# Inverse degree roots on one column, layer-norm statistics in two parts, and a quarter of W2 in another tile

### What does this kernel compute?

```python
def _layernorm(x, axis=-1, eps=1e-05):
    m = jnp.mean(x, axis=axis, keepdims=True)
    v = jnp.var(x, axis=axis, keepdims=True)
    return (x - m) / jnp.sqrt(v + eps)
...
        deg = jax.ops.segment_sum(jnp.ones_like(dst, dtype=x.dtype), dst, num_segments=n)
        dis = jax.lax.rsqrt(jnp.maximum(deg, 1.0))
        norm = (dis[src] * dis[dst])[:, None]
        for l in range(W.shape[0]):
            h = x @ W[l]
            msg = h[src] * norm
            agg = jax.ops.segment_sum(msg, dst, num_segments=n) + b[l]
            x = jax.nn.relu(agg)
...
        # the small network: only these columns of its input change
        out = out.at[..., OUTPUT_LO:OUTPUT_LO + 16].add(2.0 * oh_lo)    # 128 to 143
        out = out.at[..., OUTPUT_HI:OUTPUT_HI + 16].add(2.0 * oh_hi)    # 144 to 159
        out = out.at[..., CARRY].add(carry)                             # 160
...
            def body(acc, params):          # the 16 experts, D = 512, HID = 2048
                w1, bb1, w2, bb2, m = params
                h = jax.nn.gelu(xf @ w1 + bb1, approximate=False)
                y = h @ w2 + bb2
                return (acc + m[:, None] * y, None)
...
    x = x + _L0_gnn_ref(_layernorm(x, axis=-1), edge_index, L0_gnn_W_conv, L0_gnn_b_conv, L0_gnn_W_lin, L0_gnn_b_lin)
    x = x + _L0_ffn_ref(_layernorm(x, axis=-1)[None], L0_ffn_Wa, L0_ffn_ba, L0_ffn_Ws, L0_ffn_bs)[0]
    x = x + _L1_gnn_ref(_layernorm(x, axis=-1), edge_index, L1_gnn_W, L1_gnn_b)
    x = x + _L1_ffn_ref(_layernorm(x, axis=-1)[None], L1_ffn_Wr, L1_ffn_br, L1_ffn_W1, L1_ffn_b1, L1_ffn_W2, L1_ffn_b2)[0]
```

### What does the change do?

It does three things.

- Degrees: the root is taken and inverted on one column of 125 numbers, into dis_c; a matmul of that column against the identity spreads it along the rows in PSUM, and DVE copies it from there. The matmul that spread the degrees themselves is gone, and the scaling of h0 waits for the column instead of the finished block of C.
- Layer norm behind the small network: the statistics of columns 162 to 511, which that network doesn't change, are taken as soon as the sum in xs is there, those of columns 0 to 161 at the place of before, and the aggregation joins the two. ACT copies both halves of y3T, and seven filler matmuls are six.
- Expert weights: the first quarter of tile 2's W2 (1 MB) is loaded into XT, behind the third block of its W1, rather than into the buffer of tile 0. What lay in XT (the gathered rows, the outputs, the selector) moves to chunk 4 of xn, chunk 4 of xs, H, and the end of XT, with waits for the stores that read those chunks.

```diff
         unstep = H[:, 2392:2392 + NC]
-        disr = [H[0:NC, 1512 + b * DW:1512 + (b + 1) * DW] for b in range(2)]
+        disr = H[0:NC, 1512:1512 + NC]
         S = H[:, 0:RING * SW // 2].bitcast(BF16).rearrange("p (r n) -> p r n", r=RING)
...
+        stats2 = H[:, 2000:2000 + NCH * 12].rearrange("p (c s v) -> p c s v", c=NCH, s=2)
+
...
         hTB = FB[:, MH * SA:MH * ROWS].rearrange("p (m s) -> p m s", m=MH)
-        y_sb = [XT[:, 1024 + b * 256:1280 + b * 256] for b in range(2)]
-        y_sbB = XT[:, 384:512]
-        sel = XT[:, 1792:1792 + NCH * SA].rearrange("p (c s) -> p c s", c=NCH)
-        x_row = XT[:, 0:256]
-        x_rowB = XT[0:2 * SB_, 512:768]
+        y_sb = [xs[:, NCH - 1, b * 256:(b + 1) * 256] for b in range(2)]
+        y_sbB = H[:, 2176:2304]
+        sel = XT[:, 2048:2048 + NCH * SA].rearrange("p (c s) -> p c s", c=NCH)
+        x_row = xn[:, NCH - 1, 0:256]
+        x_rowB = xn[0:2 * SB_, NCH - 1, 256:512]
+
+        w2_two = XT[:, 0:HID].rearrange("p (m n) -> p m n", m=4)
...
             first_of_two(2)
+            sp.wait_ge(s_lgT, 2)
+            sp.dma_start(w2_two, W2[2, 0:HID // 2, :].rearrange("(p m) n -> p m n", p=128)[:, 0:4, :]).then_inc(s_w2_two, 16)
             sp.wait_ge(s_xst, 16 * 2 * NCH)
...
                 sp.dma_start(w1_sb[1][:, k, :], W1[bass.ds(e, 1), j * 256:(j + 1) * 256, :].rearrange("a (p r) n -> p (a r) n", r=2)[:, r, :]).then_inc(s_w1[1][j], 16)
-            for q in range(4):
+            for q in range(1, 4):
                 h, r = q // 2, q % 2
...
                 act.wait_ge(s_deg, t + 1)
-                if t >= 2:
-                    act.wait_ge(s_A, t - 1)
-                nc.scalar.activation(disr[t % 2], P[0:NC, 2 * (t % 3) + 1, 128:128 + DW], ACT.Sqrt, bias=ones[0:NC, 0:1]).then_inc(s_sq, 1)
+                nc.scalar.activation(dis_c[0:NC, t:t + 1], P[0:NC, 2 * (t % 3) + 1, 128 + NC:128 + DW], ACT.Sqrt, bias=ones[0:NC, 0:1]).then_inc(s_sq, 1)
...
             def scaled_h0(c):
-                act.wait_ge(s_A, c + 1)
+                act.wait_ge(s_dis, c + 1)
                 act.wait_ge(s_h0, max(1, c - 1))
...
-            act.wait_ge(s_y3, 2)
-            nc.scalar.activation(y3T[:, HALF:N_NODES], P[:, 5, 0:N_NODES - HALF], ACT.Identity, bias=b3_c[:, 0:1]).then_inc(s_y3c, 1)
+            for h, (a, b) in enumerate(HALVES):
+                act.wait_ge(s_y3, h + 1)
+                nc.scalar.activation(y3T[:, a:b], P[:, 4 + h, 0:b - a], ACT.Identity, bias=b3_c[:, 0:1]).then_inc(s_y3c, 1)
             sqrt_var()
...
             act.sem_inc(s_ycp, 1)
+            act.wait_ge(s_ost, 16 * 2 * NCH)
             act.wait_ge(s_b1T, 1)
...
                 deg = ct[t % 2][:, GROUP + LAST - 1:GROUP + LAST]
-                nc.tensor.matmul(P[0:NC, b0 + 1, 128:128 + NC], deg.to_broadcast([DW, NC]), unstep[0:DW, :], start=True, stop=True)
                 nc.tensor.matmul(P[0:NC, b0 + 1, 128 + NC:128 + DW], unstep[0:DW, :], deg, start=True, stop=True).then_inc(s_deg, 1)
...
                 tr.then_inc(s_turned, 1)
+
+            def row_of_roots(t):
+
+                pe.wait_ge(s_dis, t + 1)
+                nc.tensor.matmul(P[0:NC, 2 * (t % 3) + 1, 128:128 + NC], dis_c[0:NC, t:t + 1].to_broadcast([NC, NC]),
+                                 ident[0:NC, 0:NC], start=True, stop=True).then_inc(s_row, 1)
...
                 count_block(t)
+                row_of_roots(t - 2)
                 turn_block(t - 1)
...
                 transpose_chunk(t - 1, 6)
+            row_of_roots(3)
             turn_block(4)
...
             transpose_chunk(4, 6)
+            row_of_roots(4)
             pe.wait_ge(s_A, 3)
...
-            keep_warm(7, C[0:NC, 0, 0:DIM])
+            keep_warm(6, C[0:NC, 0, 0:DIM])
             ln_no[0] += 1
...
                 def second_a(q):
-                    if q % 2 == 0:
-                        if b or first:
+                    apart = isinstance(p, int) and i == 2
+                    if apart and q == 0:
+                        pe.wait_ge(s_w2_two, 16)
+                    elif q % 2 == 0 or (apart and q == 1):
+                        if b or first or q < 2:
                             pe.wait_ge(s_w2[b][q // 2], 16 * (p + 1))
                         else:
-                            pe.wait_ge(s_w2[0][q // 2], 16 * (p + 2))
+                            pe.wait_ge(s_w2[0][1], 16 * (p + 2))
                     elif end and q == 3:
...
                         for g in range(2):
-                            mm = nc.tensor.matmul(P[g * SA:(g + 1) * SA, 7, 0:256], hT[:, m, :], w2_sb[b][:, m, g * 256:(g + 1) * 256],
+                            w2 = w2_two[:, m] if apart and q == 0 else w2_sb[b][:, m]
+                            mm = nc.tensor.matmul(P[g * SA:(g + 1) * SA, 7, 0:256], hT[:, m, :], w2[:, g * 256:(g + 1) * 256],
                                                   start=False, stop=(m == MH - 1))
...
+            def invert_roots(t):
+                dve.wait_ge(s_sq, t + 1)
+                nc.vector.reciprocal(dis_c[0:NC, t:t + 1], dis_c[0:NC, t:t + 1]).then_inc(s_dis, 1)
+
             def into_c(t):
                 b0, cols = 2 * (t % 3), slice(t * NC, (t + 1) * NC)
-                dve.wait_ge(s_sq, t + 1)
-                link(nc.vector.reciprocal(disr[t % 2], disr[t % 2]))
-                nc.vector.tensor_copy(dis_c[0:NC, t:t + 1], disr[t % 2][:, NC:DW])
+                row = disr
+                dve.wait_ge(s_row, t + 1)
+                link(nc.vector.tensor_copy(row, P[0:NC, b0 + 1, 128:128 + NC]))
                 dve.wait_ge(s_turned, t + 1)
                 tt(C[0:NC, 0:4, cols], P[0:NC, b0, 0:4 * NC].rearrange("p (m n) -> p m n", m=4),
-                   disr[t % 2][:, 0:NC].unsqueeze(1).to_broadcast([NC, 4, NC]), ALU.mult)
-                tt(C[0:NC, 4, cols], P[0:NC, b0 + 1, 0:NC], disr[t % 2][:, 0:NC], ALU.mult).then_inc(s_A, 1)
+                   row.unsqueeze(1).to_broadcast([NC, 4, NC]), ALU.mult)
+                tt(C[0:NC, 4, cols], P[0:NC, b0 + 1, 0:NC], row, ALU.mult).then_inc(s_A, 1)
...
-            def norm(chunk_ready=None, batches=ALL_CHUNKS, ahead=0):
+            def norm(chunk_ready=None, batches=ALL_CHUNKS, ahead=0, halves=False):
...
                             chunk_ready(c)
-                        last = nc.vector.bn_stats(stats[0:NC, c, :], xs[0:NC, c, :])
+                        last = nc.vector.bn_stats(stats2[0:NC, c, 0, :] if halves else stats[0:NC, c, :], xs[0:NC, c, 0:CHANGED if halves else DIM])
                     link(last)
                     for c in range(first, end):
-                        last = nc.vector.bn_aggr(mv[0:NC, c, :], stats[0:NC, c, :])
+                        last = nc.vector.bn_aggr(mv[0:NC, c, :], stats2[0:NC, c].rearrange("p s v -> p (s v)") if halves else stats[0:NC, c, :])
                     link(last)
...
                 onehots(t, of)
+                if t >= 2:
+                    invert_roots(t - 2)
                 if t < NCH - 1:
...
                     into_c(t - 2)
+            invert_roots(NCH - 2)
             into_c(NCH - 2)
+            invert_roots(NCH - 1)
             into_c(NCH - 1)
...
             res, oh, car = sv(520, NCH, 2), sv(540, NCH * 2, 16), sv(700, NCH)
-            dve.wait_ge(s_y3, 1)
-            ts(y3T[:, 0:HALF], P[:, 4, 0:HALF], b3_c[:, 0:1], None, ALU.add).then_inc(s_y3c, 1)
+            dve.wait_ge(s_xsum, 1)
+            for c in range(NCH):
+                nc.vector.bn_stats(stats2[0:NC, c, 1, :], xs[0:NC, c, CHANGED:DIM])
             dve.wait_ge(s_y3, 3)
...
                     act2[0:NC, :].unsqueeze(2).to_broadcast([NC, NCH, 32]), ALU.mult))
-            dve.wait_ge(s_xsum, 1)
             tt(xs[0:NC, :, 128:160], xs[0:NC, :, 128:160], oh[0:NC].rearrange("p (c s) n -> p c (s n)", s=2), ALU.add)
             link(tt(xs[0:NC, :, 160:161], xs[0:NC, :, 160:161], car[0:NC, :].unsqueeze(2), ALU.add))
-            norm()
+            norm(halves=True)
...
             nc.vector.tensor_copy(oh16[0:NC], leaf[0:NC]).then_inc(s_oh, 1)
-            nc.vector.memset(x_rowB, 0.0).then_inc(s_rowB, 1)
...
+            dve.wait_ge(s_xst, 16 * 2 * NCH)
             dve.wait_ge(s_xrow, 1)
             nc.vector.tensor_copy(x_row, P[:, 0, 0:256]).then_inc(s_xrowc, 1)
+            nc.vector.memset(x_rowB, 0.0).then_inc(s_rowB, 1)
             link(stt(jump[0:NC, :], cnt16[0:NC, :], float(NE * ROWS // SA), extra[0:NC, :], ALU.add, ALU.subtract))
```

More of the change, by code:

```diff
@@ L56 @@
 FCOLS = 108
+CHANGED = 162
 NE, HID = 16, 2048
@@ L235, in build @@
         s_w1 = [[sem(f"w1_in{b}_{j}") for j in range(2)] for b in range(2)]
+        s_w2_two = sem("w2_in_tile2_quarter")
         s_w1_two, s_w2_end, s_w1q = sem("w1_in_tiles2_5"), sem("w2_in_end"), sem("tile0_w1_block_used")
@@ L251, in build @@
         s_cast = sem("edge_columns_copied")
+        s_dis, s_row = sem("degree_roots_ready"), sem("root_rows_ready")
         s_sq, s_deg, s_ct, s_turned, s_A = (sem(n) for n in
```

### What did one profiled run look like?

The page is one execution under the profiler, slowest core; times in us unless marked ns, Lnnn a source line. Parts: engine busy times, 40 slices in busy tenths (PEclk is TensorE's granted clock), DMA queues, the critical chain, the costliest instruction groups (busy, mean ns, idle before and its releaser), DMA issues.

```text
span 568.3 us, 9997 instructions
## 1 busy us (share of the span) xinstructions
PE 527.9 (93%) x3229; PEld 286.3 (50%) x3229; DVE 184.7 (32%) x556; ACT 144.5 (25%) x508; POOL 72.6 (13%) x99
## 2 busy tenths in 40 slices
PE   5889999998999999999999899999999999788884
PEld 3546668454466475445455444445555365334432
DVE  5998998746100201366720111110011101100110
ACT  3467665022011011004202222112222122202211
POOL 4000000090000000000013122112221112112011
PEclk9999999999999999999999899999999999999998
DMA  6149941003020010227899999999999999999980
GB/s 129 15 155 431 427 171 38 1 1 94 0 75 0 1 73 0 76 66 270 306 398 418 412 424 421 422 424 422 426 423 419 419 427 413 416 421 429 422 361 18
DMA packets 26514, 145.85 MB, mean 257 GB/s; under 512 B 10479, under 2 KB 12729, under 8 KB 16882
## 3 DMA queue, kind: packets, MB, share of 16 engines
q1 hardware_dynamic: 23282, 142.92, 62.3%
q0 software_dynamic: 3200, 2.50, 2.1%
HBM read 142.38 MB, written 4.72 MB: 259 GB/s over the span
## 4 chain that ended last, share of the span: by engine, by line
PE 71%; DMA 16%; DVE 6%; issue 3%; ACT 1%; POOL 1%; DVEq 0%; ACTq 0%; SPq 0%; POOLq 0%
PE P L1194 14%; PE P L1108 14%; DMA w<-in_L_ffn_W 13%; PE P L981 9%; PE P L991 7%; PE P L811 6%; PE P L1000 4%; DMA XT<-normed_rows,C 3%; PE P L1159 2%; DVE stats L1334 2%; PE P L812 1%; DVE H L1309 1%; PE P L1172 1%; PE P L837 1%; PE P L894 1%
## 5 line engine op out<-in xcount | busy, mean ns | idle before, releaser
L1194 PE MATMUL P<-w,FB 128*64 128x256 f32 x1024 | 117.0, 385 | 5.0 <-DMA w<-in_L_ffn_W 5.0
L1108 PE MATMUL P<-w,H 128*64 128x512 f32 x448 | 100.2, 595 | 8.8 <-DMA w<-in_L_ffn_W 8.3
L1194 PEld LDWEIGHTS P<-w,FB 128*64 128x64 f32 x1024 | 72.6, 138 | 43.9 <-issue 10.6
L1597 DVE COPY H<-P 128x512 f32<-128x512 f32 x30 | 20.7, 691 | 198.8 <-PE P L1108 198.4
L737 ACT ACTIVATE FB<-P,FB 128x64 f32<-128x64 f32 x256 | 54.4, 360 | 117.4 <-PE P L1159 117.4
L1108 PEld LDWEIGHTS P<-w,H 128*64 128x64 f32 x448 | 32.1, 137 | 68.5 <-issue 57.9
L811 PE MATMUL P<-H 125*126 125x500 bf16 x176 | 56.7, 399 | 4.1 <-DVE H L1309 1.7
L1309 DVE TENSOR_SCALAR H<-iota,small 125x626 bf16<-125x626 f16 x176 | 55.9, 380 | 4.6 <-PE P L812 1.6
L981 PE MATMUL P<-G,XT 128*125 128x512 f32 x120 | 52.0, 592 | 0.0
L636 ACT ACTIVATE H<-G,small 125x126 bf16<-125x126 f16 x132 | 43.9, 391 | 26.6 <-PE P L812 23.7
L991 PE MATMUL P<-C,H 125*128 125x313 f32 (+1 forms) x160 | 42.4, 425 | 0.0
(11 more groups left out here) (313 smaller groups left out, 435.5 us busy)
## 6 DMA issues: line engine op xcount, KB each, us to landing
w<-in_L_ffn_W SPq DMA_DIRECT2D x53, 2048.0 KB, 26.1
w<-in_L_ffn_W SPq DMA_DIRECT2D x14, 1024.0 KB, 9.6
G<-in_L_gnn_W SPq DMA_DIRECT2D x3, 1024.0 KB, 5.6
G<-in_L_ffn_W SPq DMA_DIRECT2D x2, 1024.0 KB, 8.2
C<-in_L_ffn_W SPq DMA_DIRECT2D x2, 1024.0 KB, 10.3
xs<-in_L_ffn_W SPq DMA_DIRECT2D x2, 1024.0 KB, 11.1
xn<-in_L_ffn_W SPq DMA_DIRECT2D x2, 1024.0 KB, 10.7
xs<-in_x SPq DMA_DIRECT2D x1, 1120.0 KB
```

The source lines that it names most:

```text
L1108: mm = nc.tensor.matmul(P[g * SA:(g + 1) * SA, h, :], xT[b][:, k, :], w1a[k][:, h, g], start=(k == 0), stop=(k == KD - 1))
L1194: mm = nc.tensor.matmul(P[g * SA:(g + 1) * SA, 7, 0:256], hT[:, m, :], w2_sb[b][:, m, g * 256:(g + 1) * 256], start=False, stop=(m == MH - 1))
```

### How fast was the old version?

| | before |
|---|---|
| time, median of 3 runs | 570.39 us (569.57 to 571.41) |
| time of the profiled execution | 570.08 us |
| its span | 568.3 us |
| granted TensorE clock, mean | 0.994 |
| PE busy | 527.9 us (93%) |
| DVE / ACT / POOL busy | 184.7 / 144.5 / 72.6 us |
| moved by DMA | 145.85 MB, mean 257 GB/s |

### Faster or slower?

Change in run time: -0.69%.

| | before | changed |
|---|---|---|
| time, median | 569.63 us (6 runs, 568.63 to 571.41) | 566.25 us (6 runs, 563.43 to 567.58) |
| ratio, 95% interval | | 0.9931 [0.9905, 0.9958] |
| profiled execution: time, span | 570.08 us, 568.3 us | 567.58 us, 565.6 us |
| granted TensorE clock, mean | 0.994 | 0.990 |
| DVE / ACT / POOL busy | 184.7 / 144.5 / 72.6 us | 181.3 / 144.8 / 72.5 us |

What follows compares the result with a forecast made beforehand. The prediction took PE's chain to bound the adjacency counting, DVE the layer norm, and full DMA engines the weight stream: 0.2 + 1.8 + 2.2 = 4.2 us off 570.4, so 566.2 us, range 564.0 to 568.6 us.

Steps and rivals of the forecast that it cites:

- The stream: Weight stream, 280 to 550 us: DMA engines full at 419 GB/s, end follows bytes left; early W2 quarter gains 2.2 us.
- its 0.3 us for that: Weight stream near 304 us: the queue runs short, losing some of the quarter's 2.5 us and leaving 2.2 us.
- the forecast's rule: Weight stream, 280 to 550 us: the end follows the bytes left; 1.05 MB at 419 GB/s is 2.5 us.
- The norm: Layer norm ahead of the GNN: DVE alone holds it; statistics on 162 columns take 1.3 us, not 3.07; gain 1.8 us.
- The degrees: Counting of the adjacency blocks: waits run through PE, not DVE's division; one small matmul exchanged for another; gain 0.2 us.
- The sum: Whole kernel: 0.2 + 1.8 + 2.2 = 4.2 us off 570.4 us, so 566.2 us.
- The way to no gain: Ahead of tile 1: early quarter delays first gather 3 us, starving the stream; 571.0 us. Within 0.3% 0.11, slower 0.05.

### Why the prediction came out right

The time forecast was 566.2 us; the changed kernel took 566.25 us in its first six runs and 565.94 us in eleven later ones. That the time was hit to 0.05 us is partly luck. The forecast took 4.2 us off 570.4 us, the median of the first three runs of the kernel before; over six runs that kernel took 569.63 us, 0.8 us less. The gain was 3.4 us in the first comparison and 3.8 us in the later one, so the forecast had it 0.4 to 0.8 us too large, and the base was about as much too high.

The main cause of the gain is the weight stream: with the quarter of W2 alone put back, the kernel took 568.01 us beside 565.94 us, so 2.1 of the 3.8 us are the quarter's. The rest is DVE's shorter norm and a faster count of the adjacency. One measurement doesn't fit: with the early quarter alone added to the kernel before, the time was 569.19 us beside 569.59 us (ratio 0.9992 [0.9975, 1.0009]), a gain of at most 1.4 us, although its profile shows the stream 2.0 us shorter. So that the quarter is worth about 2 us rests on the traces, where the stream is shorter in every profile with the early quarter; why the times of that one kernel don't show it is open. Point by point:

- **The stream.** The forecast said that the end follows the bytes left once the DMA engines are full, that 1.05 MB fit into the gaps ahead, and that of 2.5 us some is lost, leaving 2.2 us. In kind it held, and in size: 2.1 us by the times, 2.4 us by the traces. From the first gather's issue to the last tile's second layer the three profiles with the early quarter have 277.1, 277.9 and 277.6 us, the four with it in its old place 279.5 to 280.5 us. PE's speed has no part in that: the clock fell in tile 2 and cost PE 1.6 to 1.7 us there in one of those four and in two of those three, the one with 277.1 us among them. The early load put 1.2 MB more through in the 18 us around the first gather, and the kernel was 0.8 MB ahead 47 us behind it, an estimated 1.8 us at 422 GB/s. That lead stays, as both then move 422 GB/s for 223 us. What is lost is lost between, and not only near 304 us, where the forecast expected the queue to run short; its 0.3 us for that came from no row. The stretches behind the gather, of the changed kernel:

```profile
279.50:293.50 14.00, 13.19 (x148) 7.01 (x150) 4.46 (x19) 3.74 (x17) 0.18 (x1) 1.00 1.00 384
293.50:305.50 12.00, 12.00 (x105) 7.48 (x102) 1.37 (x3) 3.78 (x17) 3.39 (x6) 1.00 1.03 399
```

  and of the kernel before:

```profile
279.50:293.50 14.00, 13.17 (x148) 7.01 (x150) 4.41 (x19) 3.60 (x17) 0.18 (x1) 1.00 1.00 396
293.50:305.50 12.00, 12.00 (x106) 7.47 (x102) 1.36 (x3) 3.78 (x17) 3.39 (x6) 1.00 1.01 417
```

  The DMA engines are no idler than before, but they carry 12 and 18 GB/s less. That less is queued for them is a reading of it that no run shows by itself. The Trainium skill (page "DMA: Bandwidth & Descriptors", section "Bandwidth") gives 341 GB/s for a transfer of 1 MB and 425 GB/s for one of 16 MB, measured with transfers issued by GpSimd; the trace agrees in kind, with 384 GB/s where single megabytes are issued as buffers come free, and 422 GB/s from 320 us on. The next megabyte shows the limit of the forecast's rule. With another megabyte of the same stream left out altogether, 2.5 us by the rule, the kernel took 565.18 us, 0.8 to 1.1 us less and not clear of noise, and the stage just named took 277.4 us, no less than with the early quarter alone: the rate fell to 327 GB/s for 12 us until tile 1 gave its buffers free.

- **The norm.** The forecast said that DVE alone holds it, that 162 columns take 1.3 us instead of 3.07 us, and that the stream hands the 1.8 us on. It held. The statistics took 1.24 us, the aggregation of 12 numbers instead of 6 took 0.50 us instead of 0.44 us, and the stage from PE's last matmuls of the network to the first of the graph layers took 9.25 us instead of 11.02 us, in every profile without a clock fall in it: 1.77 us. With this part alone the kernel took 568.33 us, 1.3 us less than before (ratio 0.9975 [0.9957, 0.9993]), so a gain ahead of the full stream does reach the end: the stream starts when PE gets there, and the first gather is issued 131.5 to 131.6 us behind the first matmul of the graph layers in all eight profiles.

- **The degrees.** Here the forecast was off in size by a factor of three: 0.2 us, because PE's chain holds this stage and one small matmul replaces another. The stage, from the end of the second block's count to the aggregation, took 0.63 us less (50.63 us instead of 51.26 us, each within 0.05 us over the profiles). The forecast took it that DVE's division costs PE nothing. The traces point to a cost through the one-hot rows: PE's matmuls waited for those of DVE for 0.4 to 0.7 us with the old division, and not at all with the new one. PE's idle time in the stage fell from 1.89 to 1.42 us, its busy time from 49.39 to 49.21 us. The small matmuls are five for five, and one of them moves from the third block to the tail: from one end of a count to the next, the third block took 0.38 us less, the tail behind the last count 0.15 us more. The fourth and fifth block took 0.2 us less each. That the freed DVE fills its rows sooner, and so shortens PE's waits, fits these numbers; no run changed it by itself.

- **The sum.** The three stages add up to 0.63 + 1.77 + 2.4 = 4.8 us in the traces, and 4.2 us were forecast; the medians show 3.4 and 3.8 us. So the stages were worth a little more than forecast, and the times show less. Both profiled executions of the changed kernel lost some of it to a lower clock early on; whether that accounts for the medians isn't shown. In its first profile PE waited 3.6 us for the network's small weights, then had a granted clock of 0.57 from 28 to 32 us, and the second block's count ended 2.5 us later than in the kernel before; in the second that wait was 0.5 us, yet the clock was 0.65 from 32 to 36 us, and the count ended 1.8 us later, about 1.0 us of it by the clock. Of eight profiles, these two show it, both of the changed kernel as it is; the others, those of its parts among them, do not. Its fastest runs are 563.2 and 563.4 us; the fastest of the kernel before is 567.6 us. Whether the change makes the clock fall more likely isn't settled: two profiles of eight are too few.

- **The way to no gain.** The early quarter was to delay the first gather of token rows, 3 us. It did not: the gather took 6.72 us instead of 6.80 us. (The 571.0 us given for that case isn't what its terms add up to: 566.2 us with 1.8 and 2.2 us taken back and 3 us added is 573.2 us.)

### What carries over to other kernels?

A load moved out of a full stream into a gap ahead is worth its bytes at the stream's rate, less what the stream carries less behind it (here 0.4 of 1.2 MB); the next megabyte may be worth far less, so look at where the following buffers come free, and at GB/s rather than at the busy share. A gain far upstream still counts behind a full stream, if it is the upstream work that starts that stream. Where the effects are below half a per cent, measure each stage between two marks in the traces: here these repeat within 0.1 us ahead of the stream, while single executions of one kernel lie up to 6.3 us apart.

### What did the runs show of the hardware?

- A DMA share of 1.00 didn't mean full rate: from 6 to 20 us behind the first gather the engines carried 369 to 396 GB/s at shares of 0.98 to 1.00 in the profiles of the kernel before, the changed one and the one with the quarter put back, and 422 GB/s at 1.02 from 320 us on. The ceiling of 435 GB/s that the Trainium skill gives (page "DMA: Bandwidth & Descriptors", section "Where 436 GB/s comes from") fits the 422 GB/s; its limit of about 358 GB/s a core on the side of the HBM, which the page (section "Bandwidth") also gives as the rate with both cores of a pair streaming, did not hold this core, which ran alone: its DMA moved 419 GB/s for 270 us, nearly all of it weights.
- The granted clock fell, or didn't, behind the same wait. In the kernel before PE idles for 2.10 us until 317.85 us, for gathered rows; the stretches of that kernel show what follows:

```profile
314.00:318.00 4.00, 1.90 (x13) 0.77 (x10) 0.69 (x1) 1.75 (x8) 0.00 (x0) 1.00 0.98 400
318.00:322.00 4.00, 4.00 (x22) 2.52 (x24) 0.42 (x1) 1.75 (x8) 1.46 (x3) 0.60 1.00 383
322.00:326.00 4.00, 4.00 (x38) 2.62 (x36) 0.00 (x0) 0.00 (x0) 0.00 (x0) 0.97 1.01 424
```

  A mean of 0.60 is a stretch mostly at the lower of the two levels, 1.2 GHz, and the 64 matmuls of tile 2's second layer took 8.81 us. The changed kernel was profiled twice: behind 1.98 us of this wait the clock was 0.57 from 318 to 322 us, and behind 1.74 us it stayed at 1.00. The length of the wait doesn't decide it: with the degrees alone changed, PE idled for 2.39 us at this place, the clock stayed at 1.00, and the 64 matmuls took 7.13 us. The fall cost nothing at the end, where the tiles wait for the stream: from the first gather to the last tile's second layer the changed kernel took 277.1 us with the fall and 277.6 us without it. The Trainium skill (page "TensorE: Matmul & The Clock Gate", "Part 1: The HAM clock gate") says that the number of slow matmuls at a kernel's start differs between runs of one kernel. The two profiles of the changed kernel agree in their first 40 us (0.57 from 28 to 32 us in one, 0.65 from 32 to 36 us in the other), and differ here too, in mid-kernel.
- Fillers keep the clock up only mostly: in one profile six of them ran for 7.09 us instead of 5.40 us, with a granted clock of 0.51 for 3 us of it, and PE reached the work behind them 0.93 us late.
- Back to back, the statistics of 162 columns cost 0.25 us each and of 350 columns 0.44 us, where 512 cost 0.61 us; a reciprocal of 125x126 numbers took 0.93 us and a copy of 125x125 from PSUM 0.29 us.
